# A decoder layer on eight cores: one-hot selection matmuls on 120 rows instead of 32, four new order tables, and 62 matmuls of ones

## The chip, the cores and the metric

The kernel runs on the 8 cores of one Trainium2 chip. Each core takes 8 of the 64 sequences and no core talks to another. The time is that of the slowest core in device microseconds (us). PE is TensorE's matmul, PEld its weight load, DVE is VectorE, ACT ScalarE, POOL GpSimd, SP SyncE.

## The reference

The input `x` is 64 sequences of 128 tokens with 128 features. Three residual blocks follow, each ahead of it a layer norm:

```python
x = x + attn(layernorm(x))      # causal, 16 heads of 8, rope, alibi bias, softmax, out_w and out_b
x = x + xattn(layernorm(x))     # one head of 128 against 120 context tokens, a mask by length, softmax
x = x + ffn(layernorm(x))       # router: 4 of 16 experts out of 2 of 4 groups; silu(x@gate)*(x@up)@down
                                # for the chosen experts, and 2 shared experts for every token
```

## The kernel before, in words

Every engine works through its own table of steps (`TENSOR_ORDER`, `VECTOR_ORDER`, `SCALAR_ORDER`, `POOL_ORDER`), written out by hand as `name.number`. An engine takes its steps strictly in the table's order and waits at semaphores where a step needs another engine's result. SP issues nearly all transfers in an order of its own.

**The start.** The 8 sequences of a core are taken as four quarters of two. For each quarter there is a layer norm (A0, N1), a transpose on PE (A1), the matmuls of q, k and v (AQ, AK, AV), rope on DVE, a split of q and k into three bf16 parts on ACT, POOL and DVE (A3, B3, A4, B4), and six transfers on SP that put the parts into `stacks`, a tile of 120 rows: 64 rows for the causal mask and 56 for the products of parts and the bias. There are three such tiles; the fourth quarter takes the first again once its T steps are over.

**The attention.** A unit is one sequence and four heads, 32 units in all. S.i computes the scores (4 matmuls, 120 rows) into the one bank `pS`; DVE takes the maximum of each row (line 660). After four S units of a sequence, M on PE transposes the maxima, and ACT and DVE make `nm`, the negated maxima as 32 bf16 rows. T.i computes the scores again, transposed and with the maximum subtracted, into the one bank `pT` (4 heads); ACT takes the exponential (line 523), and T.i+1 waits for that. For the first four sequences (`BY_CHOICE`), the subtraction is a matmul of its own: line 864 multiplies a one-hot column of `of_head` on 32 rows with `nm`, and line 865 adds the scores on 120 rows in the same bank. For the other four, a small transfer (step MD, line 517) puts `nm` into the stack's rows and line 865 stands alone. V.i multiplies with v: four matmuls with 9 columns of weights, in `pV`.

**The chain of a sequence.** U copies `pV`, then C1 to C7 are the rest of attention and the cross attention of one sequence, in `pX0` or `pX1`; N2 and N3 are layer norms, for which POOL makes the reciprocal root (lines 395 and 397) and DVE the scaling (line 608).

**The experts.** Four sequences make a chunk. L3 transposes them, R and K0 to K3 are the router, E.n the gate and up matmuls of expert n (lines 949 to 951), F.n the down matmul; there are 36 of each. The expert weights come in by transfers late in SP's order, and W.0 to W.5 split them into two parts: a copy on ACT and a subtraction on POOL (line 446). E.0 needs all six. T, V and C steps of later sequences stand between the first experts.

**Ones.** `ones_r` is a tile of ones. Fifteen matmuls on it (line 778, 512 columns) stand ahead of all work on PE; nobody reads what they write.

Of the kernel before, what the change touches and what calls it, by code (L numbers as in the profile page):

```python
# [73 lines left out]


TENSOR_ORDER = steps("""
    A1.0 AK.0 AQ.0 A1.1 AV.0 A1.2 AK.1 AQ.1 AV.1 AK.2 VW.0 AQ.2 A1.3 VW.1 S.0 S.1 AK.3 S.2 S.3 AQ.3 S.4 M.0 AV.2 S.5 T.0 S.6 T.1 S.7 V.0 T.2 S.8 V.1
    M.1 T.3 V.2 S.9 T.4 S.10 V.3 T.5 S.11 V.4 C1.0 T.6 S.12 V.5 M.2 C2.0 T.7 S.13 C3.0 V.6 V.7 S.14 T.8 C1.1 S.15 T.9 C2.1 V.8 S.16 C4.0 C3.1 T.10
    C5.0 M.3 S.17 V.9 T.11 S.18 V.10 C6.0 C4.1 T.12 V.11 C5.1 S.19 T.13 C7.0 S.20 V.12 C6.1 T.14 S.21 V.13 C7.1 T.15 S.22 V.14 C1.2 V.15 S.23 M.4 C2.2
    C1.3 C3.2 C2.3 C3.3 S.24 AV.3 M.5 C4.2 S.25 T.16 C5.2 C4.3 S.26 T.17 C5.3 C6.2 S.27 T.18 C7.2 C6.3 V.16 V.17 C7.3 S.28 V.18 T.19 V.19 T.20 S.29  # L80
    L3.0 C1.4 S.30 T.21 M.6 R.0 E.0 V.20 T.22 S.31 C2.4 V.21 T.23 E.1 V.22 T.24 V.23 F.0 E.2 F.1 C3.4 T.25 E.3 M.7 C1.5 V.24 V.25 C2.5 T.26 F.2 C3.5
    E.4 T.27 V.26 F.3 T.28 E.5 C4.4 C4.5 V.27 F.4 T.29 E.6 F.5 C5.4 T.30 C5.5 E.7 V.28 F.6 V.29 C6.4 C6.5 E.8 F.7 C7.4 T.31 V.30 E.9 C7.5 F.8 C1.6
    E.10 V.31 F.9 C1.7 E.11 C2.6 C2.7 F.10 C3.6 C3.7 E.12 F.11 E.13 C4.6 C4.7 F.12 C5.6 C5.7 E.14 C6.6 F.13 C6.7 C7.6 C7.7 E.15 F.14 E.16 L3.1 F.15
    E.17 R.1 F.16 E.18 F.17 E.19 E.20 F.18 F.19 E.21 E.22 F.20 F.21 E.23 E.24 F.22 E.25 F.23 F.24 E.26 F.25 E.27 E.28 F.26 F.27 E.29 E.30 F.28 F.29
    E.31 E.32 F.30 F.31 E.33 E.34 F.32 F.33 E.35 F.34 F.35
""")

VECTOR_ORDER = steps("""
    A0.0 A0.1 N1.0 FL.2 N1.1 A0.2 AK.0 AQ.0 A3.0 N1.2 FL.3 A0.3 AK.1 A4.0 FL.6 AQ.1 AK.2 FL.7 N1.3 AQ.2 A3.1 FL.10 S.0 A4.1 S.1 A3.2 S.2 S.3 FL.11 S.4
    M.0 A4.2 S.5 S.6 S.7 AK.3 S.8 M.1 S.9 S.10 AQ.3 S.11 C1.0 S.12 A3.3 M.2 S.13 C3.0 S.14 C1.1 S.15 N2.0 S.16 C3.1 C5.0 S.17 M.3 N2.1 S.18 C5.1 S.19  # L90
    A4.3 S.20 C7.0 S.21 C7.1 S.22 C1.2 S.23 N3.0 M.4 C1.3 C3.2 N3.1 C3.3 N2.2 S.24 M.5 N2.3 S.25 C5.2 S.26 C5.3 S.27 C7.2 C7.3 S.28 N3.2 N3.3 S.29
    C1.4 L3.0 M.6 S.30 K0.0 E.0 S.31 K1.0 E.1 K2.0 E.2 K3.0 M.7 C1.5 E.3 C3.4 C3.5 E.4 N2.4 N2.5 E.5 E.6 C5.4 C5.5 E.7 E.8 C7.4 E.9 C7.5 E.10 N3.4
    C1.6 C1.7 N3.5 E.11 C3.6 C3.7 E.12 N2.6 N2.7 E.13 C5.6 C5.7 E.14 C7.6 C7.7 E.15 N3.6 N3.7 E.16 L3.1 E.17 K0.1 K1.1 E.18 K2.1 E.19 E.20 K3.1 E.21
    E.22 E.23 E.24 E.25 E.26 E.27 E.28 E.29 E.30 E.31 E.32 E.33 E.34 E.35
""")

SCALAR_ORDER = steps("""
    FL.0 A1.0 A1.1 B3.0 A3.0 B4.0 AV.0 A4.0 FL.1 A1.2 FL.4 A3.1 VW.0 B3.1 AV.1 A4.1 FL.5 B4.1 A1.3 A3.2 B3.2 FL.8 FL.9 VW.1 M.0 B4.2 A4.2 T.0 T.1 T.2
    M.1 B3.3 T.3 T.4 U.0 T.5 W.0 T.6 M.2 C2.0 T.7 U.1 A3.3 T.8 W.1 C2.1 T.9 C4.0 W.2 T.10 B4.3 M.3 P2.0 T.11 A4.3 C4.1 C6.0 T.12 U.2 P2.1 T.13 W.3
    C6.1 T.14 W.4 T.15 W.5 U.3 AV.2 M.4 C2.2 MD.4 C2.3 M.5 AV.3 C4.2 MD.5 T.16 C4.3 P2.2 T.17 C6.2 P2.3 C6.3 T.18 T.19 U.4 T.20 L3.0 T.21 M.6 R.0 MD.6  # L100
    E.0 T.22 T.23 E.1 F.0 E.2 T.24 C2.4 T.25 U.5 E.3 M.7 F.1 C2.5 MD.7 T.26 F.2 E.4 T.27 F.3 E.5 T.28 C4.4 F.4 E.6 T.29 U.6 C4.5 F.5 E.7 P2.4 P2.5
    T.30 F.6 C6.4 E.8 F.7 C6.5 E.9 T.31 F.8 E.10 U.7 F.9 E.11 C2.6 C2.7 F.10 E.12 F.11 E.13 C4.6 C4.7 F.12 P2.6 E.14 P2.7 C6.6 C6.7 F.13 E.15 F.14
    E.16 L3.1 F.15 E.17 R.1 F.16 E.18 F.17 E.19 E.20 F.18 E.21 E.22 F.19 E.23 F.20 F.21 E.24 F.22 E.25 F.23 E.26 F.24 F.25 E.27 E.28 E.29 F.26 F.27
    E.30 F.28 F.29 E.31 E.32 F.30 F.31 E.33 E.34 F.32 E.35 F.33 F.34 F.35
""")
# [85 lines left out]
def decoder(nc, x, ctxT, lens, q_side, k_side, late, rows, gate, up, down, mask_rows, bias_rows, out):  # L191
# [4 lines left out]
    with ctx:  # L196
# [574 lines left out]
        def _(pe):  # L771
# [5 lines left out]
            for _ in range(WARM):
                pe.matmul(pV[:, :].rearrange("p (j k) -> p j k", j=HU), ones_r[:, :], ones_r[:, :].unsqueeze(1).broadcast_to([128, HU, 128]),
                          start=True, stop=True)

            for step, i in TENSOR_ORDER:
# [272 lines left out]
```

## Time and profile before

| | us |
|---|---|
| median of 3 runs | 221.72 (220.93 to 222.76) |
| the profiled execution | 220.37 |
| its span, slowest core (core 6) | 218.3 |
| spans of the 8 cores | 213.5 to 218.3 |
| PE busy / DVE / ACT / POOL, core 6 | 194.7 / 136.1 / 119.0 / 102.1 |

The span goes from the first to the last instruction of a core. The page cuts it into 40 slices of 5.46 us; a digit is the busy share in tenths, and in the line PEclk the TensorE clock granted, in tenths of 2.4 GHz, so that a 5 is 1.2 GHz. Timelines give the start of an instruction, its duration, and in brackets how long the engine was idle before it and who released it. Matmuls overlap: what one costs in a row of them is the distance of the starts, not the duration.

### The profile page before, as it was taken

Reading aid. Unit: us, or ns where it says so; the run is one execution under the profiler, and the core shown is the slowest. Engines: PE = TensorE matmul, PEld = TensorE weight load, DVE = VectorE, ACT = ScalarE, POOL = GpSimd, SP = SyncE. Lnnn points to the kernel's source line nnn. Section 1 sums busy time; section 2 is a strip of 40 time slices with the busy share of each in tenths; the row PEclk is TensorE's granted clock in tenths of the full one; section 3 lists DMA queues with packets and bytes.
Section 4 is the critical chain, followed back from the end, with each engine's and each line's share of the span. In section 5 each row is a group of like instructions: output and inputs, shape, how many; then the busy total and the mean of one; then the engine's idle time right before and its main releaser. Section 6 shows DMA issues by size and latency. Waiting matters only on the chain.

```text
span 218.3 us, 3851 instructions; the slowest of 8 cores (213.5 to 218.3 us)
## 1 busy us (share of the span) xinstructions
PE 194.7 (89%) x1303; PEld 142.4 (65%) x1303; DVE 136.1 (62%) x349; ACT 119.0 (55%) x303; POOL 102.1 (47%) x137
## 2 busy tenths in 40 slices
PE   8658589999999999887897999999999699999980
...
DVE  1688843544443333777899865579688995664640
...
PEclk9988755555555555558999999999999999999998
...
GB/s 123 221 75 120 72 166 233 104 204 3 3 24 27 48 192 76 2 2 2 5 0 0 5 2 3 0 0 2 3 0 0 51 2 0 0 0 3 2 0 50
DMA packets 10731, 9.93 MB, mean 45 GB/s; under 512 B 1792, under 2 KB 10304, under 8 KB 10304
## 3 DMA queue, kind: packets, MB, share of 16 engines
...
q8 instruction: 10, 0.16, 0.3%
...
HBM read 5.99 MB, written 0.52 MB: 30 GB/s over the span
## 4 chain that ended last, share of the span: by engine, by line
PE 63%; DVE 17%; POOL 5%; issue 4%; ACT 3%; DMA 2%; SPq 1%; POOLq 1%; DVEq 0%
PE pT L865 8%; PE pY L962 7%; PE pT L864 6%; PE pV L879 6%; PE pS L836 5%; PE pX L773 5%; PE pV L962 3%; DVE th L762 3%; DVE xn1T L768 3%; DMA xl<-x_dram 2%; PE pH L949 2%; PE pH L951 2%; PE pH L950 2%; POOL kmask L435 2%; PE pU L951 2%
## 5 line engine op out<-in xcount | busy, mean ns | idle before, releaser
L660 DVE TENSOR_REDUCE mx<-pS 128x4 f32<-128x512 f32 x32 | 22.0, 688 | 26.0 <-PE pS L836 25.8
L470 POOL TENSOR_TENSOR xw<-qr,xw 128x512 f32<-128x512 f32 x18 | 23.1, 1285 | 28.8 <-ACT qr L579 14.4
L523 ACT ACTIVATE PT<-pT 128x512 f32<-128x512 f32 x32 | 19.1, 598 | 30.5 <-PE pT L865 29.7
L470 POOL TENSOR_TENSOR xw<-kr,xw 128x512 f32<-128x512 f32 x18 | 23.2, 1288 | 14.8 <-ACT kr L579 13.8
L962 PE MATMUL pY<-w_d,xn1T 128*128 128x128 f32 x216 | 29.1, 278 | 0.0
L962 PEld LDWEIGHTS pY<-w_d,xn1T 128*128 128x128 f32 x216 | 27.1, 191 | 2.4 <-issue 1.4
L762 DVE SCALAR_TENSOR_TENSOR th<-th,pH 128x512 f32<-128x512 f32 x27 | 18.5, 684 | 14.2 <-ACT th L563 13.9
L865 PE MATMUL pT<-stacks 120*128 120x128 bf16 x128 | 25.4, 262 | 0.0
L836 PE MATMUL pS<-stacks 120*128 120x128 bf16 x128 | 18.8, 297 | 2.0 <-DVE mx L660 1.8
L579 ACT ACTIVATE qr<-pY,comb 128x128 f32<-128x128 f32 x56 | 15.9, 370 | 6.3 <-PE pY L962 6.3
L768 DVE SCALAR_TENSOR_TENSOR xn1T<-th,pU 128x512 f32<-128x512 f32 x27 | 18.5, 687 | 1.0
L563 ACT ACTIVATE th<-pH 128x512 f32<-128x512 f32 x27 | 16.4, 608 | 4.9 <-PE pH L951 4.5
L864 PE MATMUL pT<-nm,of_head 32*128 32x128 bf16 x64 | 18.1, 282 | 0.3 <-ACT PT L523 0.3
L879 PE MATMUL pV<-PT,Vs 128*9 128x128 f32 x256 | 16.2, 347 | 2.0 <-DVE nm L670 1.3
L865 PEld LDWEIGHTS pT<-stacks 120*128 120x128 bf16 x128 | 11.7, 107 | 8.9 <-issue 1.1
L836 PEld LDWEIGHTS pS<-stacks 120*128 120x128 bf16 x128 | 13.1, 133 | 6.0 <-DVE mx L660 3.1
L397 POOL TENSOR_TENSOR rstd<-mv,mhalf 128x1 f32<-128x1 f32 (+1 forms) x20 | 12.5, 623 | 5.0 <-DVE mv L603 3.4
L441 POOL COPY mx<-mx 128x16 f32<-128x16 f32 x8 | 2.0, 256 | 24.3 <-DVE mx L660 24.3
L395 POOL TENSOR_SCALAR mv<-mv 128x1 f32<-128x1 f32 (+1 forms) x19 | 5.0, 265 | 17.8 <-DVE mv L600 17.7
L579 ACT ACTIVATE kr<-pY,comb 128x128 f32<-128x128 f32 x36 | 10.3, 378 | 5.3 <-PE pY L962 3.8
L949 PE MATMUL pH<-x3h,gate_l 128*128 128x512 f32 x27 | 12.5, 462 | 0.5 <-DVE th L762 0.4
L864 PEld LDWEIGHTS pT<-nm,of_head 32*128 32x128 bf16 x64 | 6.3, 98 | 10.1 <-issue 3.3
...
## 6 DMA issues: line engine op xcount, KB each, us to landing
...
```

The costliest lines, as they stand in the source:

```text
L470: pool.tensor_tensor(so_far, yw[i % 2], so_far, ALU.add).then_inc(s.acc_ok, 1)
L523: act.activation(PT[:, i % 2, :], pT[:, :], ACT.Exp).then_inc(s.p_ok, 1)
L579: last = act.activation(yw[i % 2][:, q, :], bank[:, q * SEQ:(q + 1) * SEQ], ACT.Copy, scale=comb[:, m, q, e:e + 1])
L660: dve.reduce_max(mx[:, b % 2, u * HU:(u + 1) * HU], pS[:, :].rearrange("p (j k) -> p j k", j=HU), AX.X).then_inc(s.mx_ok, 1)
L762: dve.scalar_tensor_tensor(act_a[:, i % 2, :], th[:, i % 2, :], 1.0, H_BANK[SECOND[i]][:, :], ALU.add, ALU.mult).then_inc(s.a_ok, 1)
L768: dve.scalar_tensor_tensor(gb[:, i % 2, :], act_a[:, i % 2, :], 0.5, U_BANK[SECOND[i]][:, :], ALU.mult, ALU.mult).then_inc(s.g_ok, 1)
L836: last = pe.matmul(pS[:, j * SEQ:(j + 1) * SEQ], Qs[b // QB][0:ROWS, h, seq], Ks[b // QB][0:ROWS, h, seq], start=True, stop=True)
L864: pe.matmul(cols, of_head[:, h:h + 1].broadcast_to([2 * HEADS, SEQ]), nm[:, b % 2, :], start=True, stop=False)
L865: last = pe.matmul(cols, Ks[b // QB][0:ROWS, h, seq], Qs[b // QB][0:ROWS, h, seq], start=b >= BY_CHOICE, stop=True)
L879: last = pe.matmul(pV[j * TILE:j * TILE + VC, u * SEQ:(u + 1) * SEQ], Vs[:, b // NB, b % NB, u * HU + j, :], PT[:, i % 2, j * SEQ:(j + 1) ...
L949: pe.matmul(bank, lo[:, e, :], x3h[:, m], start=True, stop=False)
L962: last = pe.matmul(Y_BANK[SECOND[i]][:, q * SEQ:(q + 1) * SEQ], gb[:, i % 2, q * SEQ:(q + 1) * SEQ], w_d[:, e, :], start=True, stop=True)
```

## The change

Three things are changed.

First, `nm` and `of_head` become tiles of 128 partitions, cleared once on POOL at the start, and line 864's matmul of the one-hot column takes 120 rows (`ROWS`) of both; rows 32 to 119 are zeros. Whoever writes `nm` writes the first 32 rows as before. The waits on the semaphore `cleared` are adapted.

Second, PE has a new step, KW.n: n matmuls of ones with 256 columns each. There are 25 such steps with 62 matmuls, 12 steps with 36 matmuls ahead of V.0 and the last ahead of M.6, just before the first expert. Before V.0 they write `pV`, after it `pU`; the first of the latter waits for DVE's rope on the fourth quarter.

Third, all four tables are new.

```diff
 TENSOR_ORDER = steps("""
-    A1.0 AK.0 AQ.0 A1.1 AV.0 A1.2 AK.1 AQ.1 AV.1 AK.2 VW.0 AQ.2 A1.3 VW.1 S.0 S.1 AK.3 S.2 S.3 AQ.3 S.4 M.0 AV.2 S.5 T.0 S.6 T.1 S.7 V.0 T.2 S.8 V.1
+    A1.0 KW.3 AQ.0 AK.0 A1.1 KW.3 AV.0 KW.1 AK.1 AQ.1 KW.3 A1.2 KW.5 AK.2 VW.0 AV.1 AQ.2 KW.5 VW.1 KW.2 S.0 A1.3 KW.4 S.1 KW.5 S.2 AQ.3 S.3 AK.3 S.4
+    M.0 AV.2 KW.2 S.5 T.0 KW.2 S.6 KW.1 T.1 V.0 KW.2 S.7 T.2 V.1 S.8 M.1 T.3 V.2 S.9 KW.1 V.3 T.4 S.10 C1.0 T.5 S.11 V.4 KW.1 T.6 S.12 M.2 C2.0 V.5
...
-        nm = sb("nm", [2 * HEADS, 2, SEQ], BF16)
-        of_head = sb("of_head", [2 * HEADS, HEADS], BF16)
+        nm = sb("nm", [128, 2, SEQ], BF16)
+        of_head = sb("of_head", [128, HEADS], BF16)
...
+                    pool.memset(nm[:, :, :], 0.0).then_inc(s.cleared, 1)
+                    pool.memset(of_head[:, :], 0.0).then_inc(s.cleared, 1)
...
+            def warm(bank, n, cols):
+                for _ in range(n):
+                    pe.matmul(bank[:, 0:cols].rearrange("p (j k) -> p j k", k=128), ones_r[:, :], ones_r[:, :].unsqueeze(1).broadcast_to([128, cols // 128, 128]),
+                              start=True, stop=True)
+
+            warm(pV, WARM, W)
+            roped = False
+            for nth, (step, i) in enumerate(TENSOR_ORDER):
+                if step == "KW":
+
+                    if TENSOR_ORDER.index(("V", 0)) > nth:
+                        warm(pV, i, QW)
+                    else:
+                        if not roped:
+                            pe.wait_ge(s.rq_ok, QUARTERS)
+                            roped = True
+                        warm(pU, i, QW)
+                    continue
...
-                            pe.matmul(cols, of_head[:, h:h + 1].broadcast_to([2 * HEADS, SEQ]), nm[:, b % 2, :], start=True, stop=False)
+                            pe.matmul(cols, of_head[0:ROWS, h:h + 1].broadcast_to([ROWS, SEQ]), nm[0:ROWS, b % 2, :], start=True, stop=False)
```

On PE, around the first S units. Before, S.0 and S.1 stand in one row (8 matmuls) and the fourth quarter's k and q between the S units:

```order
L825 MATMUL pX<-late_sb,ctxs 120x128 x4
L836 MATMUL pS<-stacks 128x128 x8
L806 MATMUL pY<-xn1T,k_sb 128x256
L807 MATMUL pY<-xn1T,k_sb 128x256
L836 MATMUL pS<-stacks 128x128 x8
L806 MATMUL pU<-xn1T,q_sb 128x256
L807 MATMUL pU<-xn1T,q_sb 128x256
```

And now:

```order
L845 MATMUL pX<-late_sb,ctxs 120x128 x4
L786 MATMUL pV<-ones_r 128x256 x2
L856 MATMUL pS<-stacks 128x128 x4
L779 MATMUL pH<-q_sb,xn 128x128 x2
L786 MATMUL pV<-ones_r 128x256 x4
L856 MATMUL pS<-stacks 128x128 x4
L786 MATMUL pV<-ones_r 128x256 x5
L856 MATMUL pS<-stacks 128x128 x4
L826 MATMUL pU<-xn1T,q_sb 128x256
L827 MATMUL pU<-xn1T,q_sb 128x256
```

Eleven matmuls of ones stand around S.0 to S.2, and the quarter's q is before its k.

On PE again, from V.15 to the first T that has no one-hot matmul, T.16. Before:

```order
L879 MATMUL pV<-PT,Vs 9x128 x4
L836 MATMUL pS<-stacks 128x128 x4
L849 MATMUL pV<-q_sb,mx 32x128
L773 MATMUL pX<-q_sb,at 128x128
L773 MATMUL pX<-q_sb,Uc 128x128 x4
L901 MATMUL pX<-late_sb,atT 128x128
L773 MATMUL pX<-q_sb,at 128x128
L901 MATMUL pX<-late_sb,atT 128x128
L836 MATMUL pS<-stacks 128x128 x4
L815 MATMUL pH<-k_sb,xn1T 128x128 x2
```

And now:

```order
L899 MATMUL pV<-PT,Vs 9x128 x8
L921 MATMUL pX<-late_sb,atT 128x128
L786 MATMUL pU<-ones_r 128x256 x3
L869 MATMUL pV<-q_sb,mx 32x128
L779 MATMUL pX<-q_sb,Uc 128x128 x4
L856 MATMUL pS<-stacks 128x128 x4
L835 MATMUL pH<-k_sb,xn1T 128x128 x2
L869 MATMUL pV<-q_sb,mx 32x128
L779 MATMUL pX<-q_sb,at 128x128
L786 MATMUL pU<-ones_r 128x256 x2
L856 MATMUL pS<-stacks 128x128 x4
```

Matmuls of ones stand ahead of M.4 (the first transpose of `mx` shown) and behind it.

On POOL, the last steps before the first sum of experts (F.0). `up_l` is the last third of the weights' split, `mv` and `rstd` belong to the layer norm ahead of the experts. Before, a third of the split is over well ahead of the norm, and one stands behind it:

```order
L454 TENSOR_TENSOR xw<-x,rows_sb 128x128
L395 TENSOR_SCALAR mv<-mv 128x1
L397 TENSOR_TENSOR rstd<-mv,mhalf 128x1
L395 TENSOR_SCALAR mv<-mv 128x1
L397 TENSOR_TENSOR rstd<-mv,mhalf 128x1
L446 TENSOR_TENSOR up_l<-up_raw,up_h 128x768
L441 COPY mx<-mx 128x16
```

And now two stand behind it:

```order
L458 TENSOR_TENSOR xw<-x,rows_sb 128x128
L396 TENSOR_SCALAR mv<-mv 128x1
L398 TENSOR_TENSOR rstd<-mv,mhalf 128x1
L396 TENSOR_SCALAR mv<-mv 128x1
L398 TENSOR_TENSOR rstd<-mv,mhalf 128x1
L450 TENSOR_TENSOR up_l<-up_raw,up_h 128x768 x2
L445 COPY mx<-mx 128x16
```

## Rows read from the trace of the kernel before

**Rows 1.** The page's 40 slices, core 6
```profile
PE   8658589999999999887897999999999699999980
DVE  1688843544443333777899865579688995664640
PEclk9988755555555555558999999999999999999998
```

**Rows 2.** Cores: span and mean granted clock
```profile
core 0: 213.5 us, clock 0.851
core 6: 218.3 us, clock 0.815
```

**Rows 3.** Core 6 by stage: busy us (instructions), granted clock, DMA share, GB/s
```profile
core 6: us, PE busy (x) PEld busy (x) DVE busy (x) ACT busy (x) POOL busy (x), PEclk, DMA share, GB/s
0.00:33.47 33.47, 24.17 (x108) 19.04 (x108) 22.03 (x61) 19.64 (x28) 18.16 (x32) 0.82 0.52 133
33.47:86.70 53.23, 52.97 (x358) 27.50 (x357) 21.74 (x53) 19.86 (x42) 17.18 (x26) 0.50 0.29 89
86.70:93.57 6.87, 5.97 (x34) 4.57 (x31) 4.78 (x17) 2.24 (x8) 2.15 (x6) 0.50 0.01 1
93.57:107.08 13.51, 10.86 (x107) 8.20 (x105) 10.38 (x24) 6.95 (x18) 6.82 (x11) 0.76 0.00 1
107.08:218.30 111.22, 100.70 (x707) 83.10 (x706) 77.19 (x199) 70.35 (x208) 57.81 (x63) 0.99 0.02 6
```

**Rows 4.** Waits from 33.47 to 86.7, core 6: total, times, longest
```profile
ACT PT L523 <- PE pT L865: 25.2, 15, 2.4
DVE mx L660 <- PE pS L836: 21.2, 16, 2.2
```

**Rows 5.** Timeline of PE, core 6, S.5 and start of T.0, half clock
```profile
32.91 0.63 PE L836 MATMUL pS<-stacks 120*128 120x128 bf16 x4
33.47 0.28 PE L864 MATMUL pT<-nm,of_head 32*128 32x128 bf16 x1
33.69 0.29 PE L865 MATMUL pT<-stacks 120*128 120x128 bf16 x1
33.91 0.28 PE L864 MATMUL pT<-nm,of_head 32*128 32x128 bf16 x1
```

**Rows 6.** Timeline of PE, core 6, T.16 alone and what follows, half clock
```profile
93.57 0.63 PE L865 MATMUL pT<-stacks 120*128 120x128 bf16 x4
93.99 0.73 PE L907 MATMUL pX<-ctxs,xn2T 128*128 128x120 f32 x2
```

**Rows 7.** Timeline of PE, core 0, T.0 and start of T.1, full clock
```profile
30.29 0.23 PE L864 MATMUL pT<-nm,of_head 32*128 32x128 bf16 x1
30.45 0.23 PE L865 MATMUL pT<-stacks 120*128 120x128 bf16 x1
...
31.48 0.40 PE L836 MATMUL pS<-stacks 120*128 120x128 bf16 x4
32.33 0.22 PE L864 MATMUL pT<-nm,of_head 32*128 32x128 bf16 x1 [0.46 <-ACT PT L523]
```

**Rows 8.** Core 0, two stretches, columns as Rows 3
```profile
17.50:33.50 16.00, 11.78 (x86) 8.48 (x85) 13.56 (x29) 10.74 (x18) 8.35 (x11) 1.00 0.55 148
34.50:80.00 45.50, 45.50 (x305) 23.74 (x304) 18.71 (x48) 17.43 (x39) 15.42 (x26) 0.50 0.31 89
```

**Rows 9.** Core 2, two stretches with no one-hot matmul, columns as Rows 3
```profile
90.00:92.50 2.50, 1.77 (x14) 1.29 (x15) 2.13 (x8) 0.82 (x4) 1.62 (x5) 1.00 0.00 0
93.00:99.00 6.00, 5.38 (x45) 4.09 (x42) 4.55 (x11) 2.88 (x10) 3.15 (x5) 0.50 0.01 1
```

**Rows 10.** Core 6 at full clock ahead of E.0, columns as Rows 3
```profile
100.20:107.00 6.80, 4.68 (x59) 3.54 (x59) 5.50 (x11) 3.56 (x8) 3.25 (x5) 1.00 0.00 1
```

**Rows 11.** Timeline of PE, core 6, first expert, 512 columns each
```profile
107.63 0.39 PE L951 MATMUL pH<-x3h,gate_h 128*128 128x512 f32 x1
107.86 0.40 PE L949 MATMUL pU<-x3h,up_l 128*128 128x512 f32 x1
```

**Rows 12.** Timeline of DVE and POOL, core 6, norm ahead of the experts
```profile
101.98 2.29 DVE L608 TENSOR_SCALAR x<-xw,mv,rstd 128x128 f32<-128x128 f32 x2
102.38 1.81 POOL L446 TENSOR_TENSOR up_l<-up_raw,up_h 128x768 fp32r<-128x768 f32 x1
```

**Rows 13.** Timeline of SP's transfers, core 6
```profile
29.44 0.44 SPq L371 DMA_DIRECT2D gate_raw<-gate_dram  x1
29.98 12.03 SPq L349 DMA_DIRECT2D stacks<-split  x6
```

More of the change, by code:

```diff
@@ L81 @@
[L81 to L84, printed above, removed]
@@ L85 @@
-    E.31 E.32 F.30 F.31 E.33 E.34 F.32 F.33 E.35 F.34 F.35
+    A1.0 KW.3 AQ.0 AK.0 A1.1 KW.3 AV.0 KW.1 AK.1 AQ.1 KW.3 A1.2 KW.5 AK.2 VW.0 AV.1 AQ.2 KW.5 VW.1 KW.2 S.0 A1.3 KW.4 S.1 KW.5 S.2 AQ.3 S.3 AK.3 S.4
+    M.0 AV.2 KW.2 S.5 T.0 KW.2 S.6 KW.1 T.1 V.0 KW.2 S.7 T.2 V.1 S.8 M.1 T.3 V.2 S.9 KW.1 V.3 T.4 S.10 C1.0 T.5 S.11 V.4 KW.1 T.6 S.12 M.2 C2.0 V.5
+    T.7 S.13 C3.0 V.6 V.7 S.14 T.8 C1.1 S.15 T.9 V.8 C2.1 S.16 C4.0 T.10 C3.1 V.9 M.3 S.17 T.11 V.10 C5.0 S.18 T.12 V.11 S.19 C6.0 C4.1 T.13 S.20 C5.1
@@ new lines @@
+    C7.0 V.12 T.14 S.21 V.13 C1.2 C6.1 S.22 T.15 C7.1 C2.2 S.23 V.14 V.15 C3.2 KW.3 M.4 C1.3 S.24 AV.3 M.5 C2.3 KW.2 S.25 C4.2 C3.3 KW.2 S.26 KW.4
+    C5.2 S.27 T.16 KW.2 C4.3 KW.1 T.17 C5.3 C6.2 S.28 V.16 C7.2 C6.3 T.18 V.17 C7.3 KW.1 V.18 S.29 T.19 KW.4 S.30 V.19 KW.2 L3.0 C1.4 S.31 KW.1 T.20
+    M.6 R.0 T.21 C2.4 E.0 V.20 T.22 C3.4 T.23 V.21 E.1 F.0 V.22 V.23 T.24 E.2 T.25 M.7 C1.5 F.1 T.26 E.3 C2.5 V.24 F.2 C3.5 E.4 F.3 V.25 V.26 T.27 E.5
+    T.28 C4.4 F.4 V.27 C4.5 E.6 F.5 C5.4 T.29 V.28 E.7 T.30 F.6 T.31 V.29 E.8 F.7 V.30 V.31 C5.5 E.9 C6.4 C6.5 F.8 C7.4 C7.5 E.10 C1.6 F.9 C1.7 E.11
@@ L86 @@
+    C2.6 C2.7 F.10 C3.6 C3.7 E.12 F.11 E.13 C4.6 C4.7 F.12 C5.6 C5.7 E.14 C6.6 F.13 C6.7 C7.6 C7.7 E.15 F.14 E.16 L3.1 F.15 E.17 R.1 F.16 E.18 F.17
+    E.19 E.20 F.18 E.21 F.19 F.20 E.22 E.23 F.21 F.22 E.24 E.25 F.23 E.26 F.24 E.27 F.25 E.28 F.26 E.29 F.27 F.28 E.30 E.31 F.29 E.32 F.30 E.33 F.31
+    F.32 E.34 F.33 E.35 F.34 F.35
 """)
 VECTOR_ORDER = steps("""
-    A0.0 A0.1 N1.0 FL.2 N1.1 A0.2 AK.0 AQ.0 A3.0 N1.2 FL.3 A0.3 AK.1 A4.0 FL.6 AQ.1 AK.2 FL.7 N1.3 AQ.2 A3.1 FL.10 S.0 A4.1 S.1 A3.2 S.2 S.3 FL.11 S.4
@@ L90 @@
[L90 to L93, printed above, removed]
@@ L94 @@
-    E.22 E.23 E.24 E.25 E.26 E.27 E.28 E.29 E.30 E.31 E.32 E.33 E.34 E.35
+    A0.0 A0.1 N1.0 FL.2 N1.1 FL.3 AQ.0 AK.0 A0.2 A3.0 A0.3 N1.2 AK.1 A4.0 N1.3 A3.1 AQ.1 AK.2 FL.6 FL.7 FL.10 AQ.2 S.0 A4.1 S.1 S.2 S.3 S.4 M.0 A3.2
+    S.5 AQ.3 S.6 S.7 S.8 A4.2 M.1 S.9 AK.3 S.10 C1.0 S.11 FL.11 S.12 M.2 S.13 C3.0 S.14 C1.1 S.15 N2.0 S.16 A3.3 C3.1 S.17 M.3 C5.0 S.18 N2.1 A4.3
+    S.19 S.20 C5.1 C7.0 S.21 C1.2 S.22 N3.0 C7.1 S.23 C3.2 M.4 C1.3 S.24 N2.2 N3.1 S.25 C3.3 S.26 M.5 C5.2 N2.3 S.27 C5.3 S.28 C7.2 C7.3 S.29 N3.2
@@ L95 @@
+    N3.3 S.30 C1.4 L3.0 S.31 M.6 K0.0 K1.0 E.0 K2.0 E.1 K3.0 E.2 M.7 C1.5 C3.4 E.3 C3.5 E.4 N2.4 N2.5 E.5 E.6 C5.4 E.7 E.8 C5.5 E.9 C7.4 C7.5 E.10
+    C1.6 N3.4 C1.7 N3.5 E.11 C3.6 C3.7 E.12 N2.6 N2.7 E.13 C5.6 C5.7 E.14 C7.6 C7.7 E.15 N3.6 N3.7 E.16 L3.1 E.17 K0.1 K1.1 E.18 K2.1 E.19 E.20 K3.1
+    E.21 E.22 E.23 E.24 E.25 E.26 E.27 E.28 E.29 E.30 E.31 E.32 E.33 E.34 E.35
 """)
 SCALAR_ORDER = steps("""
-    FL.0 A1.0 A1.1 B3.0 A3.0 B4.0 AV.0 A4.0 FL.1 A1.2 FL.4 A3.1 VW.0 B3.1 AV.1 A4.1 FL.5 B4.1 A1.3 A3.2 B3.2 FL.8 FL.9 VW.1 M.0 B4.2 A4.2 T.0 T.1 T.2
@@ L99 @@
[L99 to L102, printed above, removed]
@@ L103 @@
-    E.16 L3.1 F.15 E.17 R.1 F.16 E.18 F.17 E.19 E.20 F.18 E.21 E.22 F.19 E.23 F.20 F.21 E.24 F.22 E.25 F.23 E.26 F.24 F.25 E.27 E.28 E.29 F.26 F.27
-    E.30 F.28 F.29 E.31 E.32 F.30 F.31 E.33 E.34 F.32 E.35 F.33 F.34 F.35
+    FL.0 A1.0 A1.1 A3.0 B3.0 A4.0 AV.0 B4.0 FL.1 A1.2 B3.1 FL.4 FL.5 VW.0 AV.1 A3.1 B4.1 VW.1 A3.2 A4.1 A1.3 FL.8 FL.9 B3.2 M.0 A4.2 T.0 T.1 A3.3 T.2
+    M.1 B4.2 T.3 U.0 T.4 T.5 T.6 C2.0 B3.3 M.2 T.7 AV.2 U.1 A4.3 T.8 T.9 C2.1 W.0 T.10 M.3 B4.3 C4.0 T.11 P2.0 T.12 U.2 C4.1 C6.0 T.13 W.1 P2.1 T.14
@@ new lines @@
+    C6.1 T.15 C2.2 U.3 M.4 MD.4 W.2 C2.3 M.5 W.3 W.4 C4.2 W.5 T.16 C4.3 P2.2 T.17 C6.2 P2.3 AV.3 C6.3 T.18 MD.5 T.19 U.4 L3.0 T.20 M.6 R.0 T.21 E.0
+    C2.4 T.22 MD.6 E.1 T.23 U.5 T.24 E.2 F.0 M.7 T.25 F.1 E.3 MD.7 C2.5 T.26 F.2 E.4 F.3 T.27 E.5 T.28 F.4 E.6 U.6 C4.4 C4.5 F.5 T.29 E.7 T.30 P2.4
+    F.6 E.8 T.31 F.7 P2.5 E.9 C6.4 C6.5 F.8 E.10 U.7 F.9 E.11 C2.6 C2.7 F.10 E.12 F.11 E.13 C4.6 C4.7 F.12 P2.6 E.14 P2.7 C6.6 C6.7 F.13 E.15 F.14
+    E.16 L3.1 F.15 E.17 R.1 F.16 E.18 E.19 F.17 E.20 E.21 F.18 F.19 E.22 F.20 E.23 F.21 E.24 F.22 E.25 E.26 F.23 F.24 E.27 E.28 F.25 F.26 E.29 F.27
@@ L105 @@
+    F.28 E.30 E.31 E.32 F.29 F.30 E.33 F.31 F.32 E.34 E.35 F.33 F.34 F.35
 """)
 POOL_ORDER = steps("""
-    MS.0 A0.0 A0.1 A0.2 A3.0 MK.0 MK.1 MK.2 A4.0 XK.0 MK.3 A0.3 A3.1 XB.0 A4.1 M.0 A3.2 XB.1 MK.4 M.1 XB.2 XB.3 A4.2 M.2 MK.5 W.0 XW.0 N2.0 M.3 A3.3
-    N2.1 W.1 A4.3 XW.1 C6.0 C6.1 W.2 M.4 N3.0 N3.1 W.3 M.5 N2.2 N2.3 W.4 XW.2 C6.2 C6.3 XW.3 N3.2 N3.3 W.5 M.6 F.0 MK.6 M.7 XW.4 F.1 N2.4 N2.5 F.2
-    XW.5 F.3 MK.7 F.4 F.5 C6.4 F.6 F.7 C6.5 N3.4 N3.5 F.8 F.9 N2.6 N2.7 F.10 F.11 XW.6 XW.7 F.12 C6.6 C6.7 N3.6 N3.7 F.13 F.14 F.15 F.16 F.17 F.18
```

23 lines of the change are left out of this document (11 added, 12 removed).

## The prediction

> **What bounds the kernel now.** I read the slices first: PE is at 8 or 9 tenths nearly everywhere, but from slice 6 to slice 18 the line PEclk shows 5, so a third of the span is run at 1.2 GHz [rows 1]. Then the cores: the one with the higher mean clock, core 0, is 4.8 us shorter than core 6 [rows 2]; a change of 0.036 in the mean clock comes with 2.2% of the span. Then the stages of core 6, the slowest [rows 3]. From T.0 (33.47) to V.15 (86.70) PE is busy for 52.97 of 53.23 us at half clock, while DVE has 21.74, ACT 19.86 and POOL 17.18 us of work. Here PE alone is the bound; the waits say the same, since ACT waits for T 25.2 us and DVE for S 21.2 us [rows 4]. The stretch to T.16 (6.87 us) and the one from there to the first expert E.0 (13.51 us) are mixed, and from E.0 on 111.22 us go by at full clock with PE at 91%.
>
> **The one-hot matmul.** Four T matmuls on 120 rows alone take 0.42 us from their first start to the next step's (93.57 to 93.99), or 0.105 each [rows 6]; four S matmuls on 120 rows ahead of a 32-row one take 0.56 [rows 5]. The pair of 32 and 120 rows takes 0.22 for each of its two matmuls [rows 5], twice as much for the same 128 columns. So it is the alternation of row counts that keeps the next weights from loading under the running matmul. With both on 120 rows I take the price of the neighbours that agree in rows, 0.105. 128 matmuls (64 pairs, T.0 to T.15) x (0.22 - 0.105) = 14.7 us of PE work less at half clock. At full clock a mixed pair steps by 0.16 [rows 7] and would step by half of 0.105, 0.053. The bounds of this price: 0.22, if the chip loads no weights under a matmul here either, and 0.105.
> The Trainium skill, "TensorE: Matmul & The Clock Gate", section on packing small matmuls (The mechanism), has a rule that speaks against this: weight loads overlap with running matmuls only when their row groups differ. By it two matmuls on the same 120 rows would not overlap, and the change would save nothing here. The four T matmuls at 0.105 each [rows 6], all on the same rows, disagree with it.
>
> **The clock.** In core 0 the clock is full from 17.5 to 33.5 us, with PE busy for 74% of it; from 34.5 to 80 it is at half, with PE busy all of it [rows 8]. What differs is what PE does: in the first S, fp32 and projections; in the second the 32-row matmuls and their weight loads laid end to end. In core 6 it is still at half when T.16, the first without a one-hot matmul, begins at 93.57, and full for the second half of the 13.5 us behind it (0.76 in the mean) [rows 3]. I take it that it is full in most of the stage once the pairs are dense. Core 2 warns: with no one-hot matmul, PE busy 71%, the clock is full and falls to half right after [rows 9]. So I count stretches at half clock below. The matmuls of ones are there to fill such places.
> The same page says, in its section on what is actually happening, that the clock is throttled by default and a sustained busy window releases it. By that alone the stage with 52.97 of 53.23 us busy would be at 2.4 GHz; the row shows 0.50 [rows 3], so the trace disagrees, and that rule alone gives the change no effect on the clock (the case "half clock stays" below).
>
> **The sum, core 6 of the profiled execution.**
> Start to T.0: 33.47 us. Core 0, with fewer stretches at half clock, has its T.0 at 30.29 [rows 7]. The 33 matmuls of ones ahead of T.0 cost at full clock half of a 512-column step of 0.23, 0.115 each [rows 11], 3.8 us, against 9.3 us in which PE is idle (33.47 - 24.17) [rows 3]; I leave 0.5 in the way: 30.8. Bounds: 30.3, and 33.5 + 33 x 0.23 = 41 if all are in the way at half clock.
> T.0 to V.15: PE's 53.2 less 14.7, halved, is 19.3 us, so PE is no longer the bound. T.0 to T.1 takes 2.04 us at full clock [rows 7]; less eight times (0.16 - 0.053) it is 1.2, and sixteen are 19. What is late next is DVE: 21.74 us. Where the clock is full and S, T, V and C steps are mixed, DVE is busy for 5.50 of 6.80 us, 81% [rows 10]. 21.74 / 0.81 = 26.8. Bounds: 21.7 and 53.2 - 14.7 = 38.5.
> V.15 to T.16: the maxima of sequence 4 go through M, ACT, DVE and a transfer, which no clock shortens much. DVE has 4.78 us; between 4.78 / 0.81 = 5.9 and 6.87 I take 6.4.
> T.16 to E.0: 10.38 / 0.81 = 12.8, against 13.5 now. POOL now has two of its 1.81 us subtractions behind the norm's reciprocal root instead of one [rows 12]. The one of before lasts until 104.19; a second would end at 106.0, 1.1 us before E.0 needs it: it is hidden, and costs up to 1 us if the rest shrinks. DVE's two scalings take 2.29 us while it runs, as before.
> E.0 to the end: 111.2, no filler and no one-hot matmul there; the few steps moved I cost at nothing, hidden under PE's experts.
> The 29 fillers behind T.0: 3.3 us at full clock, half of them in the way, 1.6. The POOL memsets stand where POOL waits for the first x: nothing.
> Half-clock stretches on the slowest core: core 6's and core 0's T.0 lie 3.2 us apart; I count one such loss more over the stage: 3.2.
> 30.8 + 26.8 + 6.4 + 12.8 + 111.2 + 1.6 + 3.2 = 192.8. The execution has 2.07 us around its span (220.37 - 218.3): 194.9. It stands 1.35 below the median of the runs: 196. I round towards the floor, as DVE could do better than 81% once its inputs are never late: **195 us**.
>
> **The rivals.**
> *Full clock, as summed* (0.60): 187 to 203.
> *Clock in and out* (0.16): half clock for about half of the stage, as in core 2 after 90 us [rows 9]. Halfway to the next case, 204.5: 205.
> *Half clock stays, but the pairs are dense* (0.10): 221.7 - 14.7 + 62 x 0.23 x one half in the way (7.1) = 214. For it: nothing in the rows proves what keeps the clock down. Against: in core 0 it goes down between 33.5 and 34.5, with the first one-hot matmul at 30.29 [rows 7, 8]. With all fillers in the way it is within 1% of now (0.04 of the 0.10).
> *Weights still load alone* (0.04): at full clock 16 x 2.04 = 32.6 in place of 26.8 for the stage: 201.
> *Stacks late* (0.04): the gate weights' transfer stands ahead of the third quarter's stacks in SP's queue [rows 13], whose last issue is at 42. If S.16 comes up to 5 us earlier than they land: 200.
> *Slower* (0.06): clock at half throughout and pairs at 0.22, so that PE stays the bound, and the 62 matmuls of ones at 0.23 are 14.3 us of new work of which the idle 9.3 us of the start hide about half: 221.7 + 9 = 231. It decides from the point where the fillers plus PE's own work in the stage exceed 53 us. The low clock in the stage at 100% busy speaks for it, the 120-row neighbours against it.
>
> **The numbers.** 195 is the likeliest case. The range 186 to 209 holds nearly all of the first case, most of the second and the two at 200: about 0.8. Within 1% of 221.7 (about what a measurement of this kernel can tell from no change) is the 0.04 above; slower 0.06; faster 0.90.
>
> **What would show it.** Starts of the pair's matmuls 0.053 apart at full clock or 0.105 at half, else the first step fails. PEclk at 9 or 10 in most slices from 6 on. T.0 near 31, V.15 near 58, E.0 near 82. DVE at 80% between T.0 and V.15, and ACT's wait for T down from 25.2 to a few us. The tail still 111 us. If DVE stays at 60% with the clock full, the orders chain the engines and the second term is short. If the tail grows, its cost went where I put nothing.

## The result: 32.5 us less, and the profile after

The changed kernel takes 189.34 us (median of 4 runs, 188.80 to 190.65), the kernel before 221.81. The ratio is 0.8545, 95% interval 0.8475 to 0.8615. In a second set of six runs it took 191.04, ratio 0.8583 (0.8543 to 0.8623). Medians are over all executions of a kernel; ratios compare only undisturbed ones, with no half of the chip's cores behind the other and none far above the fastest. The profiled execution is the longest of the four, 190.65 us; its span is 188.6 (core 5), the spans of the cores are 185.1 to 188.6.

The page's slices of the changed kernel, core 5, each 4.72 us:

```profile
PE   7788899996998897998999999796996999999970
DVE  1599967985689878999765399867699957547450
PEclk9999999998799999999999999999998799999997
```

Beside [rows 1]: the thirteen 5s are gone. The clock is full but for two places of two digits each and the last slice. DVE, at 3 to 5 tenths in slices 6 to 16 before, is at 5 to 9 between T.0 and V.15 now.

Core 5 of the changed kernel by stage; busy us (instructions), granted clock, DMA share, GB/s. The bounds are T.0, the end of V.15, T.16 and E.0 as in [rows 3]:

```profile
core 5: us, PE busy (x) PEld busy (x) DVE busy (x) ACT busy (x) POOL busy (x), PEclk, DMA share, GB/s
0.00:28.60 28.60, 24.32 (x141) 19.70 (x142) 20.36 (x59) 19.19 (x27) 13.24 (x31) 1.00 0.51 134
28.60:58.09 29.49, 26.63 (x372) 19.25 (x369) 22.77 (x54) 17.33 (x41) 13.86 (x23) 0.94 0.57 158
58.09:65.33 7.24, 5.95 (x50) 4.50 (x46) 6.31 (x21) 4.25 (x9) 4.26 (x9) 1.00 0.26 104
65.33:76.38 11.05, 9.84 (x113) 7.33 (x111) 8.95 (x21) 6.62 (x19) 9.14 (x13) 1.00 0.01 3
76.38:188.60 112.22, 100.47 (x704) 84.20 (x701) 78.31 (x198) 70.90 (x209) 59.07 (x65) 0.97 0.02 6
```

Slowest core against slowest core: the start 4.9 us shorter, T.0 to V.15 23.7 shorter, to T.16 0.4 longer, to E.0 2.5 shorter, the experts 1.0 longer. Together 29.7 us of span, as much as the two profiled executions are apart (220.37 and 190.65). The 1.0 is a stretch at half clock (0.97 in the mean) that not every core has; core 1 needs 111.5 us behind E.0.

The pair of T.0 in the changed kernel, PE's timeline (start, duration):

```profile
28.60 0.22 PE L884 MATMUL pT<-nm,of_head 120*128 120x128 bf16 x1
28.66 0.22 PE L885 MATMUL pT<-stacks 120*128 120x128 bf16 x1
28.71 0.22 PE L884 MATMUL pT<-nm,of_head 120*128 120x128 bf16 x1
```

The starts are 0.055 us apart, where they were 0.22 at half clock [rows 5] and 0.16 at full [rows 7]. The waits between 28.6 and 58.1 us (total, times, longest):

```profile
POOL mx L445 <- DVE mx L664: 9.4, 3, 5.0
ACT PT L527 <- PE pT L885: 8.1, 10, 2.1
DVE mx L664 <- PE pS L856: 4.1, 5, 2.1
```

ACT's wait for T is down from 25.2 us [rows 4] to 8.1, DVE's for S from 21.2 to 4.1. PE has a wait that was not there before, for a transfer:

```profile
45.62 0.40 PE L856 MATMUL pS<-stacks 120*128 120x128 bf16 x4 [1.81 <-DMA stacks<-split]
```

This is S.16, the first unit on the third quarter's stacks. Core 1 of the same execution has neither this wait nor a stretch at half clock in the stage; from T.0 to V.15 it takes 2.3 us less than core 5:

```profile
28.14:55.33 27.19, 25.10 (x373) 18.20 (x370) 23.58 (x54) 17.22 (x41) 14.12 (x23) 1.00 0.66 187
```

### The profile page after: what moved, and what is told of

It is laid out like the page before. It is cut to its first block, busy times and chain, and to the rows that moved or that the text cites. A ratio compares the mean times of both kernels' runs of the same rounds, so it can differ in the third digit from the quotient of the medians.

```text
span 188.6 us, 3978 instructions; the slowest of 8 cores (185.1 to 188.6 us)
## 1 busy us (share of the span) xinstructions
PE 167.2 (89%) x1365; PEld 135.0 (72%) x1365; DVE 136.7 (72%) x349; ACT 118.3 (63%) x303; POOL 99.6 (53%) x139
## 4 chain that ended last, share of the span: by engine, by line
PE 43%; DVE 23%; POOL 8%; DMA 7%; ACT 7%; issue 7%; SPq 2%; POOLq 1%; ACTq 1%; DVEq 0%
PE pY L982 8%; DMA stacks<-split 5%; PE pV L982 4%; POOL xw L474 3%; PE pV L899 3%; POOL rstd L398 3%; DMA xl<-x_dram 2%; PE pH L969 2%; DVE x L612 2%; PE pX L779 2%; DVE th L768 2%; PE pH L971 2%; PE pH L970 2%; PE pU L971 2%; PE pU L969 2%
## 5 line engine op out<-in xcount | busy, mean ns | idle before, releaser
L885 PE MATMUL pT<-stacks 120*128 120x128 bf16 x128 | 15.9, 225 | 0.4 <-ACT PT L527 0.4
L856 PE MATMUL pS<-stacks 120*128 120x128 bf16 x128 | 12.8, 224 | 3.1 <-DMA stacks<-split 1.8
L786 PE MATMUL pV<-ones_r 128*128 128x256 f32 (+1 forms) x51 | 13.0, 383 | 1.0 <-POOL mone L388 1.0
L583 ACT ACTIVATE kr<-pV,comb 128x128 f32<-128x128 f32 x36 | 10.3, 371 | 5.4 <-PE pV L982 3.0
L969 PE MATMUL pH<-x3h,gate_l 128*128 128x512 f32 x27 | 13.0, 483 | 0.7 <-DVE th L768 0.6
L856 PEld LDWEIGHTS pS<-stacks 120*128 120x128 bf16 x128 | 8.0, 99 | 7.3 <-DVE mx L664 3.9
L885 PEld LDWEIGHTS pT<-stacks 120*128 120x128 bf16 x128 | 10.8, 101 | 2.2 <-issue 1.5
L899 PE MATMUL pV<-PT,Vs 128*9 128x128 f32 x256 | 12.3, 279 | 0.0
L487 ACT ACTIVATE stacks<-mask_sb 64x2048 bf16<-64x2048 bf16 x6 | 11.2, 1898 | 1.6 <-DMA mask_sb<-mask_rows_dram 1.6
L982 PEld LDWEIGHTS pV<-w_d,xn1T 128*128 128x128 f32 x72 | 10.1, 205 | 1.5 <-DVE xn1T L774 0.7
```

Of the source, the lines that this page charges most:

```text
L583: last = act.activation(yw[i % 2][:, q, :], bank[:, q * SEQ:(q + 1) * SEQ], ACT.Copy, scale=comb[:, m, q, e:e + 1])
L856: last = pe.matmul(pS[:, j * SEQ:(j + 1) * SEQ], Qs[b // QB][0:ROWS, h, seq], Ks[b // QB][0:ROWS, h, seq], start=True, stop=True)
L899: last = pe.matmul(pV[j * TILE:j * TILE + VC, u * SEQ:(u + 1) * SEQ], Vs[:, b // NB, b % NB, u * HU + j, :], PT[:, i % 2, j * SEQ:(j + 1) ...
L969: pe.matmul(bank, lo[:, e, :], x3h[:, m], start=True, stop=False)
L982: last = pe.matmul(Y_BANK[SECOND[i]][:, q * SEQ:(q + 1) * SEQ], gb[:, i % 2, q * SEQ:(q + 1) * SEQ], w_d[:, e, :], start=True, stop=True)
```

## The experiments

Twelve runs, one of them the changed kernel again. Times are medians; the changed kernel stands at 189.3 in one set and 191.0 in another, and the kernel before, measured beside each, at 220.8 to 221.9. So a difference of 2 us between sets shows nothing by itself.

**What each part is worth.** The three parts of the change, taken apart in four runs. The first puts the 32 rows back into the changed kernel:

```diff
-pe.matmul(cols, of_head[0:ROWS, h:h + 1].broadcast_to([ROWS, SEQ]), nm[0:ROWS, b % 2, :], start=True, stop=False)
+pe.matmul(cols, of_head[0:32, h:h + 1].broadcast_to([32, SEQ]), nm[0:32, b % 2, :], start=True, stop=False)
```

> The changed kernel with its orders and its 62 matmuls of ones, but the one-hot matmul on 32 rows again. Theory A (the pair's serial weight loads and the clock both hang on the 32 rows): the pair steps by 0.16 us at full clock and 0.22 at half, the clock is at half for most of the stretch from T.0 to T.16, and PE is the bound there again; 210 to 222 us. Theory B (the matmuls of ones hold the clock by themselves): the clock stays full, the pair steps by 0.16, T.0 to V.15 takes about 33 us in place of 29.5; 192 to 195 us.

Measured: 214.85 us, ratio 0.962 (0.948 to 0.977). Core 0 of it in two stretches:

```profile
30.00:35.00 5.00, 5.00 (x49) 3.04 (x48) 2.32 (x5) 1.73 (x4) 0.76 (x2) 1.00 0.81 238
36.00:78.00 42.00, 42.00 (x284) 23.11 (x284) 18.56 (x47) 14.52 (x34) 12.26 (x20) 0.51 0.34 93
```

The clock is full in the start, where the matmuls of ones stand, and for the first 8 us of the one-hot matmuls (T.0 is at 29.06, the fall at 37.1); then it is at half until they end, with PE busy for 42.00 of 42.00 us. All eight cores fall, 4 to 16 us behind their T.0. Theory A holds. The second is the kernel before with the 120 rows alone (the tiles of 128 partitions, their two memsets and waits, and line 864 on `ROWS`; orders and fillers as before):

> The kernel before with its own four orders and no new matmuls of ones; only the one-hot matmul is on 120 rows. Theory A: the pair steps by 0.055 or 0.105, the clock is full for most of the stage, T.0 to V.15 falls from 53 us to 28 to 32; 193 to 200 us. Theory B (the clock needs the matmuls of ones): the clock stays at half, only the pair gets cheaper, 14.7 us; 205 to 209 us.

Measured: 195.97 us. The one row of the stretch from T.0 to the last one-hot matmul, core 4, the slowest:

```profile
34.40:60.00 25.60, 22.38 (x334) 15.86 (x332) 21.98 (x49) 17.68 (x41) 14.16 (x22) 1.00 0.47 136
```

Full clock for all of it, without one filler. So 25.9 of the 32.5 us come with zeros in 88 rows. In the third, all KW steps are taken out of the changed kernel's table, in the fourth the one-hot is on 32 rows as well, so that only the new orders are left:

> The changed kernel without any of the 62 matmuls of ones in the gaps (the 15 at the start stay). Theory A: the fillers are a help of second rank; single stretches at half clock come back in the start and around T.16, T.0 comes up to 3 us later; 189 to 194 us. Theory B (they hold the clock): 205 us or more. A third view, that they stand in the way: 187 to 189 us.

Measured: 196.10 us, ratio 0.878 (0.854 to 0.902).

> Only the four new orders: one-hot on 32 rows, no matmuls of ones in the gaps. Theory A: half clock through the stage, PE-bound as before, 218 to 225 us. If the orders alone carry a part of the gain, it shows as under 216 us.

Measured: 219.41 us, ratio 0.982 (0.966 to 0.998). The table of medians:

| | one-hot on 32 rows | on 120 rows |
|---|---|---|
| orders of before, no fillers | 221.9 | 196.0 |
| new orders, no fillers | 219.4 | 196.1 |
| new orders and 62 fillers | 214.9 | 189.3 |

The rows give 23.3 to 25.9 us in each line, the fillers 4.6 and 6.8 (5.1 against the changed kernel's 191.0), the orders 2.5 and nothing. The third case of the third expectation, fillers in the way, is wrong; its first case, 189 to 194 us, is missed by 2 us, since the fillers carry more than it gave them.

That the orders give nothing on 120 rows hides two effects. The median of the eight cores, from the profile of each kernel, us:

| kernel, 120 rows | start to T.0 | T.0 to the last one-hot matmul | from there to E.0 | experts |
|---|---|---|---|---|
| orders of before, no fillers | 33.7 | 25.8 | 21.6 | 110.8 |
| new orders, no fillers | 29.1 | 25.5 | 24.8 | 112.0 |
| new orders, the 33 early fillers (below) | 28.5 | 25.5 | 24.0 | 111.9 |
| changed kernel | 28.5 | 26.8 | 19.9 | 111.5 |
| changed kernel again (below) | 29.2 | 25.5 | 20.0 | 111.4 |

The new orders bring the start down by 4.6 us: with the orders of before every core has a half-clock stretch there, with the new ones and no filler five of eight have none. They lose 3.2 us ahead of E.0 and 1.2 in the experts. The late fillers win back what was lost ahead of E.0, and more.

**What it is about the rows.** Two runs set the one-hot matmul to 97 and to 96 rows (the diff above, with that number):

> The changed kernel with the one-hot matmul on 97 rows in place of 120, against 120 rows of its partner. If what counts is that both matmuls of the pair reach into the same quarters of 32 rows, the pair steps by 0.055 us, the clock stays full and the time is that of the changed kernel, 188 to 191 us. If the row counts have to be equal, the pair steps by 0.16 and the time goes to 200 or more.

Measured: 191.47 us, beside 191.04 for 120 rows in the same set.

> The changed kernel with the one-hot matmul on 96 rows, one row less than in the run before this one, and one quarter of 32 rows less. By quarters of rows: the pair steps by 0.16 us at full clock again, the clock falls for part of the stage; 200 to 215 us. If 32 rows were only bad because few rows are at work, 96 are nearly as good as 120: 189 to 193 us and a clock that stays full.

Measured: 191.15 us, beside 191.04 for 120 rows. The pair on 96 and 120 rows, full clock:

```profile
30.51 0.22 PE L884 MATMUL pT<-nm,of_head 96*128 96x128 bf16 x1
30.57 0.22 PE L885 MATMUL pT<-stacks 120*128 120x128 bf16 x1
```

0.06 us. Neither equal counts nor equal quarters are needed. For 96 rows the first case of the expectation, by quarters, is wrong and the second holds. One more:

> The changed kernel with the one-hot matmul on 64 rows. 96 and 97 rows both stepped by 0.055 us next to 120, so quarters of 32 rows are not the rule. Theory A (three sizes, 32, 64 and 128 rows, 96 counts as 128, and two that differ load their weights alone): the pair steps by 0.16 at full clock; whether the clock falls then tells if it is the serial loads (it falls as with 32 rows; 205 to 215 us) or the number of rows at work (it falls for a shorter time; 195 to 203 us). Theory B (only 32 rows are bad): 0.055, 189 to 192 us.

Measured: 213.72 us (209.28 to 214.99), and it divides the cores. Core 0 at full clock, then core 0 and core 2 over the one-hot stretch:

```profile
50.24 0.23 PE L884 MATMUL pT<-nm,of_head 64*128 64x128 bf16 x1
50.40 0.23 PE L885 MATMUL pT<-stacks 120*128 120x128 bf16 x1
```

```profile
31.50:66.40 34.90, 34.85 (x346) 21.44 (x345) 22.18 (x54) 16.66 (x39) 13.46 (x23) 1.00 0.52 152
```

```profile
28.00:45.00 17.00, 16.98 (x154) 9.91 (x152) 9.94 (x21) 6.38 (x14) 3.46 (x6) 0.91 0.66 190
45.00:74.20 29.20, 29.20 (x194) 16.48 (x193) 12.34 (x33) 10.69 (x25) 10.55 (x17) 0.50 0.25 73
```

The step is 0.16 us, as on 32 rows. So beside 120 rows, 32 and 64 cost the same, and 96, 97 and 120 are alike. The runs show these two groups; none sets 32 beside 64. The Trainium skill, "TensorEngine Tiling (Array Packing)", section Tiling Modes, has modes of 128, 64 or 32 rows, and "Changing tiling mode (not just tile) drains the TensorE". The rows agree with it, if 96 and 97 rows count as the mode of 128. Read so, they give the drain a price: 0.16 less 0.055, about 0.1 us for each matmul of an alternating pair.

The clock is a matter of its own. In core 0 it is full over 34.90 us in which PE is busy for 34.85 with these drained pairs; in core 2, on the same program, it falls and stays at half until the one-hot matmuls are over. In the four executions 16 of 32 cores did the one (spans of 193.3 to 197.0, median 194.3) and 16 the other (205.4 to 212.9, median 208.0). On 32 rows, with the same step of 0.16 us at full clock and the same orders and fillers, all eight cores fell; on 96 and more the stage is at full clock but for single short stretches. So the drains do not bring the clock down by themselves: they cost about 7 us (194 against 187), and the fall 11 to 19 more, in the cores that it takes. By its time the run lies in the range that the expectation gave to the serial loads, 205 to 215, as the slowest core decides; but the half of the cores that never falls speaks against that reading. With the drains alike, 64 rows fall more rarely than 32. From 64 to 96 rows the drains go as well, so that step does not tell the two apart.

**What the fillers do, and where.** The next run has all KW matmuls on 32 rows instead of 128:

```diff
-            def warm(bank, n, cols):
+            def warm(bank, n, cols, rows=32):
                 for _ in range(n):
-                    pe.matmul(bank[:, 0:cols].rearrange("p (j k) -> p j k", k=128), ones_r[:, :], ones_r[:, :].unsqueeze(1).broadcast_to([128, cols // 128, 128]),
+                    pe.matmul(bank[:, 0:cols].rearrange("p (j k) -> p j k", k=128), ones_r[0:rows, :], ones_r[0:rows, :].unsqueeze(1).broadcast_to([rows, cols // 128, 128]),
...
-            warm(pV, WARM, W)
+            warm(pV, WARM, W, 128)
```

> The changed kernel with its 62 matmuls of ones in the gaps on 32 rows instead of 128 (the first 15 stay on 128). Theory A (what PE does with all its rows is what holds the clock): they help less than on 128 rows; 192 to 196 us, half-clock stretches at 54 to 78 us as without them (196.1). Theory B (any column that streams counts, whatever its rows): 189 to 191 us.

Measured: 198.67 us, ratio 0.897 (0.890 to 0.903): no better than no fillers at all, rather 2 us worse, and outside the 192 to 196 that theory A gave. Core 0 of it, then core 0 of the kernel without fillers and of the changed kernel, from about V.14 to about E.0:

```profile
58.00:84.00 26.00, 23.73 (x148) 17.21 (x147) 17.50 (x40) 11.12 (x27) 12.78 (x20) 0.60 0.01 2
```

```profile
54.00:80.00 26.00, 20.47 (x162) 14.76 (x161) 19.23 (x47) 12.74 (x32) 15.09 (x22) 0.67 0.08 32
```

```profile
54.00:75.00 21.00, 18.24 (x193) 13.69 (x192) 17.78 (x47) 12.35 (x32) 15.74 (x24) 1.00 0.17 58
```

With fillers on 32 rows PE is busier than without (23.73 of 26.00 against 20.47), and the clock is no higher. With fillers on all rows it is held: 1.00 in the last row. Whether the few rows are the reason, or the change of mode that such a filler makes between neighbours on 120 and 128 rows, this run cannot tell: it changes both. Two changes of mode at about 0.1 us for each of 25 groups are an estimated 5 us of PE's time, more than enough for the 2 us. The last of the set keeps the 33 fillers ahead of T.0 and drops the 29 behind:

> The changed kernel with only the 33 matmuls of ones ahead of T.0; the 29 behind are out. Without any it took 196.1 and the first expert began at 82 instead of 76 us, with half clock for 10 to 17 us between 54 and 78 us in every core. Theory A (those behind T.0 carry most of the 6.8 us): 193 to 195 us. Theory B (the early ones do): 190 to 191 us.

Measured: 193.83 us, ratio 0.878 (0.873 to 0.884). Theory A holds: the 29 late ones are worth 4 to 5 us (4.5 by the medians; ratio 0.878 against 0.8583 and 0.8545). For the 33 early ones the medians give 2.3 us, but the ratios to the kernel before, measured beside each, give nothing (0.878 with and without them), and T.0 of the median core is at 28.5 us with them and 29.1 without. So what they are worth is not shown. From the last one-hot matmul to E.0 the median core takes 24.0 us without the late ones and 19.9 with them. Core 0 without them:

```profile
54.00:78.00 24.00, 19.43 (x157) 14.11 (x155) 17.01 (x44) 11.71 (x28) 15.35 (x23) 0.68 0.11 41
```

The clock is at 0.68 where the changed kernel has 1.00. The seven that stand between T.0 and V.15 show neither gain nor cost: from T.0 to the last one-hot matmul the median core takes 25.5 us without any filler, and 25.5 with all in the second profile of the changed kernel. The 26.8 of the first profile come from the stacks.

**The wait for the stacks.** In the changed kernel the gate weights go out on SP ahead of the third quarter's stacks, and in the profile shown above S.16 waits 1.8 us for these in core 5, 0.6 to 1.3 in six more cores and not at all in core 1. One line moved:

```diff
-            sp.dma_start(gate_raw[:, :, :], gate).then_inc(s.gate_in, 16)
             stack(2)
+            sp.dma_start(gate_raw[:, :, :], gate).then_inc(s.gate_in, 16)
```

The changed kernel again, beside it, and the edit:

> The changed kernel itself, for comparison on this chip: 189 us.

> The changed kernel with one line of SP's order moved: the gate weights' transfer behind the third quarter's stacks instead of ahead of them. In the changed kernel S.16 waits 1.8 us for those stacks (landing 45.6, issued 28.8 to 38.5 behind the gate weights). Theory A (this wait is on the path up to the first expert): 1 to 2 us faster than the changed kernel. Theory B (DVE's work of 22.8 us and what it waits for elsewhere set the stage): no difference above 0.5 us. If the gate weights come too late for their split, it is slower.

Measured: 191.04 and 191.00 us, ratios 0.8583 and 0.8595 (0.8572 to 0.8619). But this pair does not test the wait: in the changed kernel's profile of this set no core has it. S.16 of its core 5, with nothing in brackets:

```profile
43.79 0.38 PE L856 MATMUL pS<-stacks 120*128 120x128 bf16 x4
```

From T.0 to the last one-hot matmul all eight cores take 25.5 us. In the first profile core 1, without the wait, takes 25.5 as well, and the five with the wait and a full clock 26.1 to 26.9, longer by just their waits of 0.6 to 1.3; from there to E.0 all six take about 20. So the wait, where it comes, is on the path to E.0 with its whole length. The moved line brings a wait of its own, in its slowest core, 1:

```profile
ACT gate_h L479 <- DMA gate_raw<-gate_dram: 2.8, 1, 2.8
```

PE then stands still for 2.5 us and a stretch at half clock follows: this core, and core 3 with a wait of 2.6, take 28.2 and 28.0 us from T.0 to the last one-hot matmul, the other six 25.5. So the split of the gate weights was moved as well (W.0 on ACT from ahead of T.10 to behind T.11, on POOL behind A4.3):

> The changed kernel with the gate weights' transfer behind the third quarter's stacks, and the first third of their split (W.0) one T step later on ACT and behind the fourth quarter's split on POOL, since with the transfer moved alone ACT waited 2.8 us for the gate weights. If the wait for the stacks is on the path, 1 to 2 us faster than the changed kernel: a ratio to the kernel before of 0.850 to 0.855 against its 0.8583. If not, 0.858.

Measured: 189.40 us, ratio 0.857 (0.853 to 0.861), against 0.8583 in one set and 0.8545 in the other. No difference that these runs can tell. What the transfer gives back is taken elsewhere, and the profile shows where: no core waits for the stacks, but in all eight PE now waits 1.8 us for a maximum of DVE. In core 0:

```profile
51.71 0.40 PE L856 MATMUL pS<-stacks 120*128 120x128 bf16 x4 [1.79 <-DVE mx L664]
```

In seven of them a stretch at half clock follows, and from T.0 to the last one-hot matmul they take 27.4 to 27.5 us. No version here beats the changed kernel.

## Why the prediction came out, point by point

The forecast was 195 (186 to 209), faster with 0.90; measured 189.3. The case named as likeliest, full clock as summed, is the one that came. Its own steps did not all hold.

**The bound.** PE alone, from T.0 to V.15: shown, by ACT's and DVE's waits of 25.2 and 21.2 us that went to 8.1 and 4.1 when PE's work shrank and its clock came back.

**The price of the pair.** 0.105 at half and 0.053 at full clock for each matmul; measured 0.055. The reason given for it, unequal row counts, was too broad: 96 beside 120 steps by 0.06. What counts is on which side of the line between 64 and 96 rows the two stand. The trace of the changed kernel is also against the rule of the Trainium skill on row groups that was weighed there ("TensorE: Matmul & The Clock Gate", The mechanism): two matmuls on the same 120 rows start 0.055 apart.

**The clock.** That it comes back was right, and the bare 120 rows do it (196.0). The reason was wrong in part. I took dense pairs for what holds the clock and drained ones for what lowers it; core 0 on 64 rows has drained pairs and full clock throughout. What tells 32 rows from 64 is the number of rows, as their drains are alike: all eight cores fell on 32, half of them on 64. Above that, and for the fillers on 32 rows, rows and drains change together. What decides when the clock falls in a core stays open.

**The sum** (core 6 forecast, core 5 measured):

| term | forecast | measured |
|---|---|---|
| start to T.0 | 30.8 | 28.60 |
| T.0 to V.15 | 26.8 | 29.49 |
| V.15 to T.16 | 6.4 | 7.24 |
| T.16 to E.0 | 12.8 | 11.05 |
| experts | 111.2 | 112.22 |
| fillers in the way, half-clock stretches | 4.8 | within the rows above |
| span | 192.8 | 188.6 |

The term that failed is the last: 3.2 us for half clock and 1.6 for fillers. Six of the eight cores have no half-clock stretch ahead of E.0, the other two one each; the fillers behind T.0 brought 4 to 5 us instead of costing 1.6. The step charged them for their columns and gave them nothing back, though core 2's fall behind 71% busy [rows 9] is the kind of place where they work. The start was over by 2.2: core 0's 30.29 [rows 7], taken as the floor, still had a stretch at half clock in it. What removes such stretches there is in the main the new orders, which the sum gave nothing: without any filler T.0 of the median core is at 29.1. T.16 to E.0 was over by 1.7.

T.0 to V.15 was under by 2.7 in core 5, and there two things come on top that the term left out: the 1.8 us for the stacks, the mechanism of the rival "stacks late", which I had priced at up to 5, and a stretch at half clock behind it (0.94). Core 1, with neither, takes 27.2, and the second profile of the changed kernel 27.2 in every core: the term itself was right to 0.4 us. Its reason is less sure. DVE is busy for 23.58 of these 27.19 us, 87% and not 81%, with 23.6 us of work and not 21.7; PE is busy for 25.10, where I had 19.3, and nothing tried here says which of the two is the bound now.

So errors of opposite sign hide each other: 2.2, 1.7 and 4.8 us too much, 2.7, 0.8 and 1.0 too little, in sum 4.2 of span. The step from span to median had 2.07 and 1.35 added and 1.2 rounded off; measured, the median stands 1.3 below the profiled execution. That the total is off by only 5.7 us is in part luck.

**POOL.** Two subtractions behind the norm, at no cost: shown. They run from 71.43 for 3.58 us, until 75.0, and E.0 begins at 76.38:

```profile
71.43 3.58 POOL L450 TENSOR_TENSOR up_l<-up_raw,up_h 128x768 fp32r<-128x768 f32 x2
```

**The rivals.** "Clock in and out" came in small: cores 2 and 5 have one half-clock stretch each between T.0 and V.15. "Weights still load alone" was priced at 201: on 64 rows, in the cores with full clock, it is 194 of span, so some 196; with the clock's fall it is 214. "Half clock stays" at 214 met nothing: no kernel with dense pairs kept half clock. The slower case, at 231, needed half clock, serial pairs and fillers as a burden; that very kernel is the one with 32 rows and all fillers, and it is at 214.9, faster than before: with the fillers it takes 4.6 us less than without, so they are no burden, and in seven of eight cores the clock is full in its start.
